# Layer 3's attention in pairs of sequences: a software pipeline over three pairs, phase on VectorE, five-operation filter

**Trace summary.** The page is one execution under the profiler, slowest core; times in us unless marked ns, Lnnn a source line. Parts: engine busy times, 40 slices in busy tenths (PEclk is TensorE's granted clock), DMA queues, the critical chain, the costliest instruction groups (busy, mean ns, idle before and its releaser), DMA issues. The chain is left out here.

```text
span 8804.4 us, 88841 instructions
## 1 busy us (share of the span) xinstructions
PE 6051.3 (69%) x27714; PEld 4354.8 (49%) x27714; DVE 5115.3 (58%) x10701; ACT 3651.5 (41%) x9940; POOL 1153.7 (13%) x1212
## 2 busy tenths in 40 slices
PE   6888888888778882629997093647775666665456
PEld 5666766666556661516665082334443333433323
DVE  7999999999233332053335013238887666666746
ACT  4555565555323330112222022436665566566200
POOL 0000000000000006610001771000000000000375
PEclk6555565655555555555555555558887555555555
DMA  1000000000000001410000150000000000000022
GB/s 23 1 1 1 1 1 1 1 1 1 1 1 0 0 0 43 105 41 0 0 0 33 27 149 31 0 3 1 1 1 3 0 0 0 0 0 0 20 61 82
DMA packets 161165, 139.76 MB, mean 16 GB/s; under 512 B 95663, under 2 KB 140402, under 8 KB 158926
## 3 DMA queue, kind: packets, MB, share of 16 engines
q1 hardware_dynamic: 130990, 110.86, 4.5%
q0 software_dynamic: 29856, 25.02, 1.3%
HBM read 94.20 MB, written 41.11 MB: 15 GB/s over the span
## 5 line engine op out<-in xcount | busy, mean ns | idle before, releaser
L2780 PE MATMUL L0t_bW<-L0t_w,L0t_hidden 128*124 128x64 f32 (+1 forms) x2560 | 522.5, 386 | 120.8 <-ACT L0t_hidden L2825 120.8
L2780 PEld LDWEIGHTS L0t_bW<-L0t_w,L0t_hidden 128*124 128x124 f32 x2560 | 482.0, 290 | 185.2 <-ACT L0t_hidden L2825 132.8
L2337 ACT ACTIVATE L2f_probs<-L2f_probs,L2f_negmax 124x124 f32<-124x124 f32 x1024 | 316.4, 388 | 95.2 <-DVE L2f_negmax L2414 94.7
L2815 ACT ACTIVATE L0t_qk<-L0t_bP,L0t_inv 124x128 f32<-124x128 f32 x640 | 241.4, 377 | 274.3 <-PE L0t_bP L2728 273.9
L1412 ACT ACTIVATE L3a_probs<-L3a_probs,L3a_negmax 124x124 f32<-124x124 f32 x512 | 196.4, 385 | 254.0 <-DVE L3a_negmax L1480 254.0
L360 ACT ACTIVATE L1a_probs<-L1a_bS,L1a_negmax 124x124 f32<-124x124 f32 x512 | 178.3, 375 | 289.0 <-DVE L1a_negmax L395 289.0
L3083 POOL MEMSET L0z_xT<- 1x496 f32 x2 | 1.0, 506 | 2231.4 <-POOLq L60 2231.3
L2948 DVE TENSOR_REDUCE L0t_score<-L0t_prod 124x4 f32<-124x64 f32 (+9 forms) x640 | 289.7, 512 | 2.2
L2658 DVE TENSOR_TENSOR L0t_prod<-L0t_v,L0t_e 124x64 f32<-124x64 f32 (+9 forms) x640 | 286.1, 520 | 3.5 <-ACT L0t_e L2870 3.5
L2653 DVE TENSOR_TENSOR L0t_prod<-L0t_qk 124x64 f32<-124x64 f32 (+9 forms) x640 | 284.2, 516 | 2.2
L2961 DVE TENSOR_REDUCE L0t_o<-L0t_prod 124x64 f32<-124x64 f32 (+9 forms) x640 | 278.3, 508 | 0.1
(11 more groups left out here) (798 smaller groups left out, 16453.1 us busy)
## 6 DMA issues: line engine op xcount, KB each, us to landing
L1f_w<-in_L1f_w SPq DMA_DIRECT2D x188, 128.0 KB, 2.1
L3f_w<-in_L3f_w SPq DMA_DIRECT2D x93, 195.0 KB
L0f_w<-in_L0f_w SPq DMA_DIRECT2D x140, 128.0 KB, 2.1
L1f_sorted<-L1f_zeros SPq DMA_DIRECT2D x4, 1527.5 KB, 10.8
L1f_xs<-L1f_sorted SPq DMA_DIRECT2D x47, 130.0 KB, 2.5
L0f_sorted<-L0f_zeros SPq DMA_DIRECT2D x4, 1137.5 KB, 8.4
L0f_xs<-L0f_sorted SPq DMA_DIRECT2D x35, 130.0 KB, 2.4
L0t_frames<-in_L0t_frames SPq DMA_DIRECT2D x8, 532.0 KB, 13.6
```

The lines of the kernel that those rows point to most:

```text
L2337: ins = nc.scalar.activation(p, p, ACT.Exp, bias=negmax[:, s % 2, n, e:e + 1])
L2780: mm = nc.tensor.matmul(region(k), hidden[:, k % 2, m, cols(k // 2)], w2[:, m, 0:width(k)], start=False, stop=(m == 1), skip_group_check=True)
L2815: nc.scalar.activation(qk[:, u, k, :], pair[0:NT, k % 2, at:at + 2 * D], ACT.Copy, scale=inv[:, 0, k:k + 1])
```

**Old kernel.**

| | before |
|---|---|
| median time | 8824.83 us |
| the profiled execution's own time | 8806.3 us |
| its span in the profile | 8804.4 us |
| TensorE (PE) busy, whole span | 6051.3 us (69%) |
| VectorE (DVE) busy | 5115.3 us (58%) |
| ScalarE (ACT) busy | 3651.5 us (41%) |
| GpSimd (POOL) busy | 1153.7 us (13%) |

**Task.**

```python
def qrt_damping(x):
    return jnp.sin(C1 * x) * jnp.exp(-(x * x) / PHI) + jnp.cos(C2 * x)

def ttt_filter(scores):
    int_scores = (jnp.abs(scores) * PHI_INT).astype(jnp.int32)
    mod9 = int_scores % 9
    chaos = (mod9 == 0) | (mod9 == 3) | (mod9 == 6)
    penalty = jnp.where(chaos, jnp.float32(PHI_INV), jnp.float32(1.0))
    return scores * penalty
...
q = split_heads(x @ Wq + bq)
k = split_heads(x @ Wk + bk)
v = split_heads(x @ Wv + bv)
scores = jnp.einsum('bhqd,bhkd->bhqk', q, k) / jnp.float32(math.sqrt(D_K))
scores = ttt_filter(scores)
attn = jax.nn.softmax(scores, axis=-1)
attn = attn * qrt_damping(attn)
ctx = jnp.einsum('bhqk,bhkd->bhqd', attn, v)
ctx = ctx.transpose(0, 2, 1, 3).reshape(B, S, D_LATTICE)
return ctx @ Wo + bo
```

**Patch.** The stage goes through 32 pairs in steps. Step p works on three pairs at once, and on the scores of a fourth: it finishes pair p-1 (transposes, products with the values, output projection), does the normalization, phase, sines, falloff and damping of pair p, the filter and exponentials of pair p+1, and queries, keys and scores of pair p+2. Two single banks bA and bB take the place of the double bank bAB. The scaling of the probabilities by C1/2pi goes from ScalarE to VectorE, which then makes the whole phase without a hand-over. The filter tests rounding in three operations in place of five, and its last product takes both halves of the score bank in one operation.

The added lines (the functions that they replace are those above; declarations and blank lines are left out):

```diff
+    PT = 2 * NT
+    PAIRS = NB // 2
...
+        oT = sb("oT", [128, 2, 4, NT])
+        bA = ps("bA", [128, 512])
+        bB = ps("bB", [128, 512])
...
+        upto = lambda p, s=1: START + 2 * p + s + 1
+        quarters = lambda p, j: START + 4 * p + j + 1
+        def steps(eng, step):
+            flags = lambda p: dict(back=0 <= p - 1 < PAIRS, this=0 <= p < PAIRS, next=0 <= p + 1 < PAIRS, after=0 <= p + 2 < PAIRS,
+                                   drained=p >= 2)
+            for p in (-2, -1, 0, 1):
+                step(p, p % 2, **flags(p))
+            with eng.Fori(1, (PAIRS - 2) // 2) as i:
+                step(i * 2, 0, **flags(2))
+                step(i * 2 + 1, 1, **flags(3))
+            for p in (PAIRS - 2, PAIRS - 1, PAIRS):
+                step(p, p % 2, **flags(p))
...
+            def step(p, u, back, this, next, after, drained):
+                o = 1 - u
+                if this:
+                    for s, bank in enumerate((bA, bB)):
+                        if s == 0 and next:
+                            pe.wait_ge(qk_taken, quarters(p + 1, 3))
+                        if s == 1 and drained:
+                            pe.wait_ge(y_taken, START + p - 1)
+                        at = (2 * u + s) * NT
+                        nc.tensor.matmul(bank[0:NT, :], xT[:, at:at + NT], wqkv[:, 2 * NL:3 * NL],
+                                         start=True, stop=True).then_inc(v_made, 1)
                 def turn(s):
+                    pe.wait_ge(damped, upto(p - 1, s))
+                    if s or drained:
+                        pe.wait_ge(pT_taken, upto(p - 1, s) - 1)
                     for n in range(NH):
                         mm = nc.tensor.transpose(bP[0:NT, n // 4, (n % 4) * NT:(n % 4 + 1) * NT],
+                                                 probs[:, 2 * o + s, n * NT:(n + 1) * NT], core.ident[0:NT, 0:NT])
                     mm.then_inc(pT_made, 1)
+                def weigh(s, bank):
+                    pe.wait_ge(pT_taken, upto(p - 1, s))
                     for j in range(4):
                         for half in range(2):
                             h = 2 * j + half
+                            mm = nc.tensor.matmul(bank[half * HD:(half + 1) * HD, j * NT:(j + 1) * NT],
+                                                  v[:, 2 * o + s, h * HD:(h + 1) * HD],
+                                                  probsT[:, s, (half * 4 + j) * NT:(half * 4 + j + 1) * NT],
                                                   start=True, stop=True)
                     mm.then_inc(o_made, 1)
+                if back:
+                    turn(0)
+                if after:
+                    pe.wait_ge(xg_ready, START + p + 3)
+                    if this:
+                        pe.wait_ge(v_taken, upto(p, 0))
+                    elif next:
+                        pe.wait_ge(qk_taken, quarters(p + 1, 3))
+                    for s in range(2):
+                        x = xg[:, 2 * u + 1, :] if s else xg[:, 2 * u:2 * u + 2, :].rearrange("p s f -> p (s f)")
+                        mm = nc.tensor.transpose(bA[0:x.shape[1], s * NT:(s + 1) * NT], x, core.ident[0:NT, 0:NT])
+                    mm.then_inc(x_turned, 1)
+                if back:
+                    if this:
+                        pe.wait_ge(v_taken, upto(p, 1))
+                    weigh(0, bB)
+                    turn(1)
+                    if after:
+                        pe.wait_ge(x_taken, START + p + 3)
+                    weigh(1, bA)
+                if after:
+                    pe.wait_ge(x_taken, START + p + 3)
                     for j in range(4):
+                        if j < 2 and back:
+                            pe.wait_ge(o_taken, upto(p - 1, j))
+                        elif j < 2 and this:
+                            pe.wait_ge(v_taken, upto(p, 1))
+                        elif j < 2 and next:
+                            pe.wait_ge(qk_taken, quarters(p + 1, 3))
+                        if j >= 2:
+                            pe.wait_ge(qk_taken, quarters(p + 2, j - 2))
+                        bank = (bB, bA)[j % 2]
+                        for half in range(2):
+                            n = 2 * j + half
+                            mm = nc.tensor.matmul(bank[:, half * PT:(half + 1) * PT], wqkv[:, n * 128:(n + 1) * 128],
+                                                  xT[:, 2 * u * NT:(2 * u + 2) * NT], start=True, stop=True)
+                        mm.then_inc(qk_made, 1)
+                    pe.wait_ge(qk_taken, quarters(p + 2, 3))
+                def scores(s):
+                    if next:
+                        pe.wait_ge(filtered, upto(p + 1, s))
+                    for j in range(4):
+                        for half in range(2):
+                            rows = slice(half * HD, (half + 1) * HD)
+                            mm = nc.tensor.matmul(bS[0:NT, s, half, j * NT:(j + 1) * NT],
+                                                  qkT[rows, j, s * NT:(s + 1) * NT],
+                                                  qkT[rows, 4 + j, s * NT:(s + 1) * NT], start=True, stop=True)
+                    mm.then_inc(scores_made, 1)
+                if after:
+                    scores(0)
+                if back:
+                    pe.wait_ge(o_taken, upto(p - 1))
+                    for s in range(2):
+                        to = bB[0:NT, s * D:(s + 1) * D]
+                        nc.tensor.matmul(to, ones[:, :], bo[:, :], start=True, stop=False)
+                        for j in range(4):
+                            mm = nc.tensor.matmul(to, oT[:, s, j, :], wo[:, j, :], start=False, stop=(j == 3))
+                    mm.then_inc(y_made, 1)
+                if after:
+                    scores(1)
+            steps(pe, step)
...
+            def step(p, u, back, this, next, after, drained):
+                o = 1 - u
                 def magnitude(s):
+                    act.wait_ge(scores_made, upto(p + 1, s))
+                    if back:
+                        act.wait_ge(damped, upto(p - 1, s))
                     for half in range(2):
+                        ins = nc.scalar.activation(fold[:, 2 * o + s, half * 4 * NT:(half + 1) * 4 * NT], bS[0:NT, s, half, 0:4 * NT],
                                                    ACT.Abs, scale=1618.0 / 8 / 3)
                     ins.then_inc(folded, 1)
+                def take_turned(s):
+                    act.wait_ge(pT_made, upto(p - 1, s))
+                    for half in range(2):
+                        ins = nc.scalar.copy(probsT[:, s, half * 4 * NT:(half + 1) * 4 * NT], bP[0:NT, half, 0:4 * NT])
+                    ins.then_inc(pT_taken, 1)
+                def take_value(s):
+                    act.wait_ge(v_made, upto(p, s))
+                    nc.scalar.copy(v[:, 2 * u + s, :], (bA, bB)[s][0:NT, :]).then_inc(v_taken, 1)
+                def take_x():
+                    act.wait_ge(x_turned, START + p + 3)
+                    nc.scalar.copy(xT[0:D, 2 * u * NT:(2 * u + 2) * NT], bA[0:D, 0:PT]).then_inc(x_taken, 1)
+                def take_weighed(s):
+                    act.wait_ge(o_made, upto(p - 1, s))
+                    nc.scalar.copy(oT[:, s, :, :].rearrange("p j t -> p (j t)"), (bB, bA)[s][:, 0:4 * NT]).then_inc(o_taken, 1)
+                def take_queries_and_keys(j):
+                    act.wait_ge(qk_made, quarters(p + 2, j))
+                    nc.scalar.copy(qkT[:, 2 * j:2 * j + 2, :].rearrange("p n t -> p (n t)"),
+                                   (bB, bA)[j % 2][:, 0:2 * PT]).then_inc(qk_taken, 1)
+                def waves(s):
+                    act.wait_ge(normed, upto(p, s))
+                    k = 2 * u + s
+                    nc.scalar.activation(fold[:, k, :], fold[:, k, :], ACT.Sin, scale=TURN)
+                    nc.scalar.activation(work[:, k, :], probs[:, k, :], ACT.Sin, bias=halfpi[:, :],
+                                         scale=-C2).then_inc(waves_ready, 1)
+                def falloff():
+                    own_done = InOrder(act, act_own, p * 2)
+                    for s in range(2):
+                        k = 2 * u + s
+                        own_done(nc.scalar.activation(low[:, k, :], probs[:, k, :], ACT.Square))
+                        nc.scalar.activation(low[:, k, :], low[:, k, :], ACT.Exp, scale=-1.0 / PHI).then_inc(falloff_ready, 1)
                 def exponentials(s):
+                    act.wait_ge(filtered, upto(p + 1, s))
+                    k = 2 * o + s
                     for n in range(NH):
+                        e = probs[:, k, n * NT:(n + 1) * NT]
+                        ins = nc.scalar.activation(e, e, ACT.Exp, bias=negmax[:, k, n:n + 1], accum_out=sums[:, k, n:n + 1])
                     ins.then_inc(exp_done, 1)
+                if next:
+                    magnitude(0)
+                if this:
+                    take_value(0)
+                    take_value(1)
+                if back:
```

(172 more changed lines are left out.)

48 lines of the change are left out of this document (removed).

**Forecast.** The step was taken as set by TensorE, whose order has most waits: 25.9 + 2.1 + 0.9 + 1.5 = 30.4 us, taken as 30.5; 32 x 30.5 = 976, plus 45 gives 1021 us; kernel 8505 us, range 8430 to 8590.

**Effect.** Faster: a run takes 4.2% less time than it did.

The kernel takes 8455.24 us (median of 4 runs, 8437.80 to 8464.03) where it took 8825.31 us (4 runs): a ratio of 0.958, 95% interval 0.956 to 0.959, or 370 us less. The measured time lies within the forecast's range of 8430 to 8590; its 8505 us was 50 us too high.

What follows compares the result with a forecast made beforehand.

Steps and rivals of the forecast that it cites:

- the engines of the old order take turns: In the stage before, no engine full over 1350 us; alternation inside a group of four sets its length, 42.2 us a pair.
- 25.9 us of work: TensorE's own work per pair in the new stage, unchanged by the change: 828/32 = 25.9 us.
- two copies of transposes: TensorE's two transposes each wait for ScalarE's 1.05 us copy before the products: 2.1 us a step.
- behind the sines: The third quarter of queries and keys waits about 0.9 us for the first pair of sines and its table load.
- signals: Signals in TensorE's step were put at perhaps 1.5 us.
- 24.9 us a pair for VectorE: VectorE's work per pair after losing one 1.19 us operation per sequence net: (871.9 - 76.3)/32 = 24.9 us.
- 24.7 for ScalarE: ScalarE's work per pair: 25.4 us, less 2.1 for two scalings, plus 1.3 for added table loads, gives 24.7 us.
- Filling and draining: Start and end of the pipelined stage: an estimated 45 us added to 32 steps of 30.5 us.
- forecast 1021: Length of the new stage: 32 x 30.5 = 976 us plus 45 us, 1021 us.
- The saving: The stage loses about 320 us of its 1350 or so; nothing outside it changes, giving a kernel of 8505 us.
- the granted clock to stay at 0.54: TensorE's granted clock in the stage was assumed to stay at 0.54 after the change.
- the table loads: ScalarE gains one more pair of table loads per four sequences, 1.28 us a pair of sequences.

**Why the prediction was right, and where it was off.**

The forecast said that the engines of the old order take turns, and that the pipeline would give each of them other pairs' work to do. That is the main cause of the 370 us. With the same 842 us of TensorE work at the same granted clock, the stage fell from 1358.4 to 1003.8 us, and what went is idle time: TensorE's fell from 516 to 162 us, ScalarE's from 540 to 205 and VectorE's from 491 to 216. A pair cost 1358.4/32 = 42.5 us before; a step now takes 30.76 us.

The shorter filter is not the cause. With the old filter put back into the pipeline VectorE worked 124 us more, its wait before the residual shrank by 123 us, and the stage took 1008.2 us: 350 of the 355 us were still saved. In the old order without the pipeline, the short filter and VectorE's own phase together took the stage to 1183.0 us, half of the saving: there ScalarE's exponentials wait for VectorE's filter (254.0 us before, 120.8 us then). A granted clock of 0.60 in place of 0.54 had a share in that half which was not separated. A pipeline with the scaling left on ScalarE was not tried, so what the phase without a hand-over is worth inside the pipeline is not shown; with 31 us more ScalarE work in the falloff the stage grew by 1.6 us.

That TensorE's order with its hand-overs sets the step fits the runs, but not term by term. Forecast: 25.9 us of work, 2.1 us for two copies of transposes, 0.9 us behind the sines, 1.5 us of signals, 30.4 in all. Measured per step: 841.7/32 = 26.3 us of work, 68.4/32 = 2.1 us for the copies, 48.8/32 = 1.5 us behind the sines, and in place of the signals a wait of 0.7 us for the last copy of queries and keys ahead of the first score tile. Work and sines were 1.0 us too low and the signals 0.8 us too high, so it is in part luck that the step came out within 0.3 us. The 25.9 us came from a stretch of 1350 us that cuts off the ends of the stage, and the 0.9 us is what the wait is in the steps at 1.2 GHz (0.87 us); where TensorE ran at 2.4 GHz it came earlier and waited 2.60 us. The work of the other two was forecast as 24.9 us a pair for VectorE and 24.7 for ScalarE and is 24.6 and 25.0. VectorE has 5.5 us to spare in a step, and ScalarE about 1 us where it waits for the transposes.

The 50 us that the forecast was too high have three parts. Filling and draining were put at 45 us beyond 32 full steps; measured are 1003.8 - 32 x 30.76 = 19.5 us, because the steps at both ends have less to do: the last three, without queries, keys or scores, took 25.2, 21.8 and 21.6 us. With the step 0.26 us too short that leaves the new stage 17 us below the forecast 1021. The saving was then written as about 320 us, where 1350 - 1021 is 329, as if the old stage took 1341 us; it takes 1358.4, another 17 us. The last 15 us lie outside the stage and are chance: in the two profiled executions they are Layer 0's attention, untouched code that had a granted clock of 0.52 in place of 0.50, and with the old filter in the pipeline they did not come (the kernel took 345 us less than the kernel before on the same chip, the stage 350 us less).

The forecast took the granted clock to stay at 0.54, and in the mean it did (0.55), for which it gave no reason: that is luck. As a constant of TensorE's round it was wrong: with the second score tile computed twice, TensorE had 512 more instructions and the stage fell to 939.1 us at a clock of 0.69. So the step of 30.76 us is TensorE's round mostly at 1.2 GHz, not a floor of the three engines' work. The Trainium skill's page "TensorE: Matmul & The Clock Gate", Part 1, says that the throttled state is the default and that activity releases it; the runs agree in the sign: with added TensorE work the mean granted clock rose from 0.55 to between 0.57 and 0.69. What exactly in the order of the work brings it stays open: doubling the first score tile, equally much work in the same unbroken stretch, gave 0.65 but only 990.4 us, and doubling one quarter of the queries and keys gave 0.57 and 1004.4 us.

On the table loads the forecast counted 1.28 us each, and 64 loads of 1283 ns are what the trace has. The Trainium skill's page "ScalarE: Activation LUTs", section "What ACT_TABLE_LOAD costs", adds a drain and comes to about 2.66 us for a switch. The trace here does not show that drain: a copy ended at 7362.09 us, the load began at 7362.11 and the sine at 7363.40, so a switch cost 1.3 us, and the measurement decides.

**What to carry to other kernels.**

When three engines are each about 60% busy in a stage and none is full, look for phases that make them take turns, and price a pipelined step as one round of the engine whose program order holds the most hand-overs: its work plus each wait in it (here 26.3 us and about 4.5 us). Operations saved on an engine that has a longer wait in every step were worth next to nothing here, though in the unpipelined order the same saving, with VectorE's own phase, was worth half the gain, so savings measured in the old order must not be added to the pipeline's. Count a pipeline's draining steps with only the work that they still have.

**What the runs showed that was not expected.**

More work made the kernel faster. A second, redundant pass over a 124x992 score tile in each of 32 steps shortened the stage from 1003.8 to 939.1 us, as the granted clock rose from 0.55 to 0.69 and one product of the values (two instructions) went from 2.07 to 1.12 us. The same work one place earlier in the order raised the clock nearly as far (0.65) and gave back 13 us only: TensorE's busy time fell by 55 us where it had fallen by 100, and its idle time rose by 41 us where it had risen by 35. So the mean clock of a stage did not tell what it gave back; it matters which work falls under it.

In the changed kernel the clock changes within a step. Four stretches of 5 us within one step, from the first transposes on (columns as in the windows above):

```profile
7352.00:7357.00 5.00, 4.19 (x27) 3.39 (x25) 4.85 (x6) 3.41 (x8) 1.14 (x1) 0.50 0.00 0
7357.00:7362.00 5.00, 3.77 (x31) 2.94 (x28) 4.83 (x7) 2.10 (x4) 0.00 (x0) 0.76 0.00 0
7362.00:7367.00 5.00, 2.40 (x10) 1.77 (x9) 4.86 (x6) 4.97 (x7) 0.00 (x0) 0.92 0.00 0
7367.00:7372.00 5.00, 4.26 (x22) 3.15 (x21) 4.86 (x6) 4.29 (x6) 0.00 (x0) 0.50 0.00 0
```

In this step it rose to 2.4 GHz after TensorE's unbroken stretch of scores, projection, values and transposes, and was back at 1.2 GHz after the 2.60 us wait behind the sines: granted late, when TensorE had the least to do (2.40 of 5.00 us busy at 0.92), and gone when the long stretch began again. The unbroken stretch alone does not bring it: it came again from 7370.18 us on, and the whole next step, from 7377.2 to 7408.5 us, ran at 0.50. From there on every second step got the 2.4 GHz; why is open.
